# A causal attention kernel: broadcast of reciprocals placed amid the next tile's transfers, part of the light transfers asked for by ScalarE

### What does this kernel compute?

```python
xn = _layernorm(x)                                  # x: (2, 1024, 512)
q = rmsnorm((xn @ Wq.T) by head, q_norm_w)          # 32 heads of 128
k = rmsnorm((xn @ Wk.T) by head, k_norm_w)          # 8 heads of 128
v = xn @ Wv.T                                       # 8 heads of 128
scores = q . k / sqrt(128) + slope[head] * (key - query), -1e30 above the diagonal
s = (softmax(scores) @ v) @ Wo.T
g = silu((silu(xn @ w_gate.T) * (xn @ w_up.T)) @ w_down.T)   # inner width 1376
out = x + s * g
```

### What does the change do?

Four things are done at once. SyncE asks for the broadcast of a tile's reciprocals (`rec_home`) not behind that tile's own 16 transfers, but in the middle of those of the next tile; `rec_out` becomes two semaphores for it. Of the 16 transfers of tiles 0 to 3 and 7, four (`k == 3`) are asked for by ScalarE (`send_probs`), near the start of the next step, and twelve by SyncE. `LANDS_LATE` goes: in every step the first four high and low halves of the probabilities come near the start, and what remains of the low halves comes before the last `turn_blocks` of the step. Step 4 makes its first three score chunks ahead of the projection, as steps 5 to 7 did, and `high_k`/`low_k` of the next unit's first tile come a little earlier.

```diff
@@ -53,7 +53,6 @@
 BLOCKS, SQUARE = 4, 32
 LAG = 2
 HIGH_SLOTS = 4
-LANDS_LATE = range(LAG, LAG + 3)
 HOMES = 2 * TILES - 1
 HOME_AT = [HOMES - 1 - i if i % 2 else 0 for i in range(TILES)]
 PER_TURN = BLOCKS * BLOCKS * 16
@@ -151,7 +150,7 @@
         qk_high, qk_low = sem("qk_high"), sem("qk_low")
         probs_turned = sem("probs_turned")
         probs_high, probs_low = sem("probs_high"), sem("probs_low")
-        rec_done, rec_out = sem("rec_done"), sem("rec_out")
+        rec_done, rec_out = sem("rec_done"), [sem("rec_out0"), sem("rec_out1")]
         weighed, att_scaled = sem("weighed"), sem("att_scaled")
         att_high, att_split = sem("att_high"), sem("att_split")
         out_proj, y_added = sem("out_proj"), sem("y_added")
@@ -205,7 +204,16 @@
             chunks = G * HEAD_CHUNKS[i] if i < TILES else 0
             if first or not chunks:
                 return 0, 0, chunks
-            return (SBANKS, 2 * SBANKS, chunks) if i > HT else (0, SBANKS, chunks)
+            return (SBANKS, 2 * SBANKS, chunks) if i >= HT else (0, SBANKS, chunks)
+
+        def sent_by_act(i, k):
+
+            return k == BLOCKS - 1 and i in (TILES - 1, *range(HT))
+
+        def block_of(i, a, b):
+
+            homes = pT_lo[:, HOME_AT[i]:HOME_AT[i] + i + 1, :].bitcast(F32).rearrange("p j (a n) -> p j a n", a=BLOCKS)
+            return homes[b * SQUARE:(b + 1) * SQUARE, :, a], by_chunk[i % 2][a * SQUARE:(a + 1) * SQUARE, 0:i + 1, b]
 
         def early(t):
 
@@ -266,30 +274,31 @@
                 alone(rec_done, t)
                 if t > 2:
                     alone(rec_back[slot], (t - 1) // 2 * 16)
-                sp.dma_start(rec_out_at[slot].rearrange("g p -> p g"), rec[:, i % 2, :], allow_slow_non_contiguous=True).then_inc(rec_out, 16)
-
-            def turn_probs(U, i):
+                sp.dma_start(rec_out_at[slot].rearrange("g p -> p g"), rec[:, i % 2, :], allow_slow_non_contiguous=True).then_inc(rec_out[slot], 16)
+
+            def rec_home(U, i):
+
+                t = tile(U, i)
+                slot = t % 2
+                alone(rec_out[slot], (t + 1) // 2 * 16)
+                if t > 2:
+                    alone(att_split, t - 2)
+                sp.dma_start(att[i % 2][:, :], rec_out_at[slot:slot + 1].rearrange("a g p -> a (g p)").to_broadcast([P, G * P])
+                             ).then_inc(rec_back[slot], 16)
+
+            def turn_probs(U, i, first):
 
                 t = tile(U, i)
                 alone(probs_turned, t * G)
                 if t > 2:
                     alone(weighed, homes_free(U, i))
-                homes = pT_lo[:, HOME_AT[i]:HOME_AT[i] + i + 1, :].bitcast(F32).rearrange("p j (a n) -> p j a n", a=BLOCKS)
                 for a in range(BLOCKS):
+                    if a == BLOCKS // 2 and not (first and i == 0):
+                        rec_home(U - (i == 0), (i - 1) % TILES)
                     for k in range(BLOCKS):
-                        b = (a + k) % BLOCKS
-                        sp.dma_start(homes[b * SQUARE:(b + 1) * SQUARE, :, a], by_chunk[i % 2][a * SQUARE:(a + 1) * SQUARE, 0:i + 1, b]
-                                     ).then_inc(probs_back[t % 2], 16)
-
-            def rec_home(U, i):
-
-                t = tile(U, i)
-                slot = t % 2
-                alone(rec_out, t * 16)
-                if t > 2:
-                    alone(att_split, t - 2)
-                sp.dma_start(att[i % 2][:, :], rec_out_at[slot:slot + 1].rearrange("a g p -> a (g p)").to_broadcast([P, G * P])
-                             ).then_inc(rec_back[slot], 16)
+                        if not sent_by_act(i, k):
+                            to, what = block_of(i, a, (a + k) % BLOCKS)
+                            sp.dma_start(to, what).then_inc(probs_back[t % 2], 16)
 
             for b in range(B):
                 def loads(U, i, last):
@@ -319,8 +328,9 @@
                 def attention(U, first, last):
                     for i in range(TILES):
                         rec_away(U, i)
-                        turn_probs(U, i)
-                        rec_home(U, i)
+                        turn_probs(U, i, first)
+                        if last and i == TILES - 1:
+                            rec_home(U, i)
                         loads(U, i, last)
 
                 def load_chunk(c, k, half):
@@ -584,6 +594,17 @@
                 act.wait_ge(att_scaled, U * TILES + i - LAG)
                 act.activation(attT_hi[:, :], att[(i - LAG - 1) % 2][:, :], ACT.Copy).then_inc(att_high, 1)
 
+            def send_probs(U, i):
+                t = tile(U, i)
+                act.wait_ge(probs_turned, t * G)
+                if t > 2:
+                    act.wait_ge(weighed, homes_free(U, i))
+                for a in range(BLOCKS):
+                    for k in range(BLOCKS):
+                        if sent_by_act(i, k):
+                            to, what = block_of(i, a, (a + k) % BLOCKS)
+                            act.dma_start(to, what).then_inc(probs_back[t % 2], 16)
+
             def high_o(U, part, used):
                 if part == 0:
                     act.wait_ge(o_in, (U + 1) * 16)
@@ -625,6 +646,8 @@
                 def step(U, i, first, last):
                     if not (first and i <= LAG):
                         high_att(U, i)
+                    if i <= TILES and not (first and i == 0):
+                        send_probs(U - (i == 0), (i - 1) % TILES)
                     N, n = U + (i + 1) // TILES, (i + 1) % TILES
                     V, p = U - (i < LAG), (i - LAG) % TILES
                     ahead, between, chunks = parts_of(i, first)
@@ -637,10 +660,9 @@
                             if n:
                                 high_k(N, n, first)
 
-                    if i not in LANDS_LATE:
-                        for j in highs[:HIGH_SLOTS]:
-                            high_probs(V, p, j)
-                        highs = highs[HIGH_SLOTS:]
+                    for j in highs[:HIGH_SLOTS]:
+                        high_probs(V, p, j)
+                    highs = highs[HIGH_SLOTS:]
                     for h in heads[:ahead // 2]:
                         exp(U, i, h)
                     heads = heads[ahead // 2:]
@@ -659,10 +681,6 @@
                             high_w(U + 1, c)
                     if not first:
                         turned()
-                    if i in LANDS_LATE:
-                        for j in highs:
-                            high_probs(V, p, j)
-                        highs = []
                     if next_w:
                         for c in range(2, DC):
                             high_w(U + 1, c)
@@ -675,10 +693,10 @@
                         for j in highs:
                             high_probs(V, p, j)
                         highs = []
+                    if i == TILES - 1 and not last:
+                        high_k(U + 1, 0, False)
                     for h in heads[-1:]:
                         exp(U, i, h)
-                    if i == TILES - 1 and not last:
-                        high_k(U + 1, 0, False)
                     if first and i == 0 and U == 0:
                         for t in range(HT, HT + 2):
                             high_x(0, t)
@@ -820,7 +838,7 @@
                 t = tile(U, i)
                 dve.wait_ge(exped, t * G)
                 if t > 2:
-                    dve.wait_ge(rec_out, (t - 2) * 16)
+                    dve.wait_ge(rec_out[t % 2], (t - 1) // 2 * 16)
                 dve.reciprocal(rec[:, i % 2, :], row_sum[:, i % 2, :]).then_inc(rec_done, 1)
 
             def low_probs(U, i, j):
@@ -918,10 +936,9 @@
                     V, p = U - (i < LAG), (i - LAG) % TILES
                     lows = [] if i >= TILES + LAG or first and i < LAG else list(range(p + 1))
                     heads = list(range(G)) if chunks else []
-                    if i not in LANDS_LATE:
-                        for j in lows[:HIGH_SLOTS]:
-                            low_probs(V, p, j)
-                        lows = lows[HIGH_SLOTS:]
+                    for j in lows[:HIGH_SLOTS]:
+                        low_probs(V, p, j)
+                    lows = lows[HIGH_SLOTS:]
                     if first and i == 0:
                         early_norms(tile(U, 2))
                     if first and i == 1 and U == 0:
@@ -936,36 +953,28 @@
                         low_q(N, n, first and n)
                         if n:
                             low_k(N, n, first)
-                    if i in LANDS_LATE:
-                        for j in lows[:2]:
-                            low_probs(V, p, j)
-                        lows = lows[2:]
                     if not (first and i <= LAG):
                         if first and i == LAG + 1:
                             dve.wait_ge(y_free, b + 1)
                             dve.memset(y[:, TILES - LAG - 1:TILES, :], 0.0).then_inc(y_zero, 1)
                             dve.wait_ge(y_zero, b + 1)
                         add_y(U, i, first)
```

(16 more changed lines are left out.)

### What does the profiler show before the change?

How to read it: one execution, slowest core, us unless ns; L and a number is a source line. 1 busy time by engine, 2 the same in 40 slices (tenths; PEclk the granted TensorE clock), 3 DMA queues, 4 the chain that set the end, 5 groups by cost and what they waited for, 6 DMA issues and landing times.

```text
span 2421.3 us, 36949 instructions
## 1 busy us (share of the span) xinstructions
PE 2231.1 (92%) x10928; PEld 1858.2 (77%) x10928; DVE 1792.2 (74%) x3788; ACT 1331.3 (55%) x3700; POOL 810.4 (33%) x2053
## 2 busy tenths in 40 slices
PE   5889989999999999899988999999999999998998
PEld 5677877877777777678876777777787888776887
DVE  5787869797979797932457888888888888887132
ACT  3555656565656565543345565656565666654333
POOL 1323333333333333234514132423242434231443
PEclk9999999999999999899999999999999999999999
DMA  2685948585858695843317759485858686858232
GB/s 92 117 118 92 143 74 135 110 127 108 136 98 131 107 125 107 141 111 134 131 41 131 103 106 131 100 137 107 129 106 130 106 131 120 117 102 144 93 103 104
DMA packets 432681, 277.08 MB, mean 114 GB/s; under 512 B 104672, under 2 KB 399712, under 8 KB 428512
## 3 DMA queue, kind: packets, MB, share of 16 engines
q1 hardware_dynamic: 432480, 274.72, 62.6%
HBM read 119.12 MB, written 4.46 MB: 51 GB/s over the span
## 4 chain that ended last, share of the span: by engine, by line
PE 51%; SPq 20%; DVE 9%; issue 7%; DMA 5%; POOL 5%; ACT 5%; ACTq 0%; DVEq 0%; POOLq 0%
SPq L281 19%; PE out_ps L410 9%; PE out_ps L422 7%; PE score_ps L396 5%; PE score_ps L484 5%; PE qkv_ps L484 5%; PE even_ps L373 3%; PE qkv_ps L373 3%; DMA pT_lo<-probs 3%; POOL qkv_lo L1067 3%; PE third_ps L396 3%; PE even_ps L500 2%; DVE probs L817 2%; DVE probs L806 2%; DVE pT_lo L829 2%
## 5 line engine op out<-in xcount | busy, mean ns | idle before, releaser
L829 DVE TENSOR_TENSOR pT_lo<-pT_lo,pT_hi 128x512 fp32r<-128x512 f32 x576 | 374.6, 689 | 134.1 <-ACT pT_hi L580 132.5
L572 ACT ACTIVATE probs<-probs,low_min 128x896 f32<-128x896 f32 (+7 forms) x512 | 395.3, 782 | 136.1 <-DVE low_min L806 133.3
L580 ACT ACTIVATE pT_hi<-pT_lo 128x512 fp32r<-128x512 f32 x576 | 331.2, 624 | 177.7 <-PE out_ps L410 94.4
L817 DVE STREAM_TRANSPOSE probs<-probs 128x896 f32<-128x896 f32 (+7 forms) x512 | 372.3, 753 | 0.0
L1037 POOL TENSOR_SCALAR rs_x<-sq_sum 128x5 f32<-128x5 f32 x122 | 28.2, 232 | 955.6 <-ACT natural L548 953.9
L410 PE MATMUL out_ps<-pT_hi,kv_hi 128*128 128x512 f32 x576 | 242.5, 421 | 66.0 <-issue 48.7
L585 ACT ACTIVATE attT_hi<-att 128x512 fp32r<-128x512 f32 x128 | 81.0, 633 | 346.8 <-DVE att L837 342.9
L806 DVE CUSTOM_DVE_ANT_0 probs<-score_ps,rel_sb,slope 128x384 f32<-128x384 f32 (+5 forms) x352 | 204.0, 590 | 51.6 <-DMA pT_lo<-probs 36.9
L410 PE MATMUL out_ps<-pT_hi,kv_lo 128*128 128x512 f32 x576 | 232.0, 403 | 0.0
L410 PE MATMUL out_ps<-pT_lo,kv_hi 128*128 128x512 f32 x576 | 231.7, 402 | 0.0
L396 PE MATMUL score_ps<-kv_hi,qT_hi 128*128 128x384 f32 (+5 forms) x512 | 179.9, 351 | 54.7 <-DVE low_min L806 51.4
(11 more groups left out here) (201 smaller groups left out, 6092.4 us busy)
## 6 DMA issues: line engine op xcount, KB each, us to landing
qkv_raw<-w_ffn_dram SPq DMA_DIRECT2D x44, 768.0 KB, 4.4
att<-rec_out_at SPq DMA_DIRECT2D x128, 256.0 KB, 4.8
pT_lo<-probs SPq DMA_DIRECT2D x256, 128.0 KB
pT_lo<-probs SPq DMA_DIRECT2D x256, 112.0 KB
pT_lo<-probs SPq DMA_DIRECT2D x256, 96.0 KB
qkv_raw<-w_qkv_dram SPq DMA_DIRECT2D x15, 1536.0 KB
pT_lo<-probs SPq DMA_DIRECT2D x256, 80.0 KB
o_raw<-w_o_dram SPq DMA_DIRECT2D x16, 1024.0 KB, 8.9
```

The lines of the kernel that those rows point to most:

```text
L572: act.activation(row, row, ACT.Exp, scale=-1.0, bias=low_min[:, i % 2, h, HEAD_CHUNKS[i] - 1:HEAD_CHUNKS[i]], accum_out=row_sum[:, i % 2, ...
L580: act.activation(pT_hi[:, (U * TURNS + n) % HIGH_SLOTS, :], home(i, j).bitcast(F32), ACT.Copy).then_inc(probs_high, 1)
L817: dve.transpose(row, row).then_inc(probs_turned, 1)
L829: dve.tensor_tensor(out=home(i, j), in0=home(i, j).bitcast(F32), in1=pT_hi[:, (U * TURNS + n) % HIGH_SLOTS, :].bitcast(F32), op=ALU.subtra ...
```

### How fast was the old version?

| | |
|---|---|
| time, median of 2 runs | 2417.44 us (2409.65 to 2425.23) |
| profiled execution: its own time, its span | 2423.18 us, 2421.3 us |
| PE (TensorE matmul) busy | 2231.1 us, 92% of the span |
| DVE (VectorE) busy | 1792.2 us, 74% |
| ACT (ScalarE) busy | 1331.3 us, 55% |
| POOL (GpSimd) busy | 810.4 us, 33% |
| granted TensorE clock, mean | 0.978 |
| chain that ended last, by engine | PE 51%, SPq (SyncE's queue) 20%, DVE 9%, issue 7%, DMA 5%, POOL 5%, ACT 5% |
| q1, share of 16 DMA engines | 62.6% |

### What was predicted before the run?

TensorE, busy 92% of the span, was taken to bound the kernel. Gains of 30 (score banks), 15 (weighing) and 10 us (clock), less 20 us for ScalarE's requests, net 35 us: 2382 us, 1.5% faster, range 2340 to 2425 us.

### What happened to the run time?

Slower: a run takes 2.4% more time than it did.

The changed kernel takes 2479.77 us, median of 11 runs (2462.67 to 2497.38), beside 2421.6 us for the kernel before in 10 runs: 1.024 times as long, 95% interval 1.0207 to 1.0274.

The account below looks back on a forecast made before the run.

Parts of the forecast that it names:

- the broadcast's move: In SyncE's queue: moving it takes its wait out, but that wait was short, 0.45 us of work and no gap.
- ScalarE's requests: In ScalarE's queue: 2.6 us in each of 80 steps, 208 us, mostly filling idle time; 20 us on the path.
- The gains: On TensorE: score-bank waits fall by say 30 us, start-of-weighing waits by perhaps 15 us.
- its slack: In SyncE's queue: four of sixteen requests leave in five of eight tiles, saving 2.6 us per light tile, 13 us per unit.
- TensorE's wait for score banks: On TensorE: of 51.4 us, the 37.8 us behind the probability transfers largely go, say 30 us.
- The start of weighing: On TensorE: 48.7 us in 69 short waits, of which perhaps 15 us go as early low halves let it start.
- The clock: On TensorE: the clock, which dipped to 0.87 after a gap of 3 us, gives back some 10 us.
- The strongest way to the other side: Steps 2 to 4: early high halves head ScalarE's queue, waiting for late squares; about 2465 us; slower by over 2%: 0.08.

### Why was the prediction wrong?

The kernel became 2.4% slower, where 1.5% faster was forecast. The main cause is the new place of the broadcast of the reciprocals. Put alone into the kernel before, it costs 3.9% (2527.11 beside 2432.29 us for the kernel before on the same chip). With the broadcast put back behind the tile's own requests, the changed kernel takes 1.0097 times as long as the kernel before instead of 1.024 times (2414.47 beside 2392.31 us). The second cause is that ScalarE makes its requests ahead of the high halves of the probabilities: moved behind them, they take the ratio from 1.024 to 1.0131 (2421.56 beside 2392.31 us), and with both mended it is 1.0044 (2441.68 beside 2432.29 us).

**The step that failed: the broadcast's move was counted as free.** The prediction looked only at what the move takes out of SyncE's queue (0.45 us of work, no gap) and put no price on what it adds. The broadcast of a tile was asked for 21.5 us after the reciprocals had left, not 12.8 us (medians of 128 tiles). Where it lay on the chain that ended last it then took 7.79 to 10.98 us to land; before, it lay nowhere on that chain and landed in 4.8 us (median; the slowest 11.6 us). That it also lands later on average amid other transfers is likely, but not shown, as the profile gives no median for the changed kernel. Its reader is VectorE's scaling of the attention's output, at the head of a step, and it waited 34.2 us, where before it did not wait for it at all; with the move alone in the kernel before it waited 85.3 us. SyncE, which may not overwrite the reciprocals' slot in DRAM until the broadcast has been read from it, waited 42.1 us more at the head of its own queue and held the next tile's requests. The runs do not say how the loss divides between these two waits, and the waits do not measure it: with the high and low halves of steps 2 to 4 late again they were 15.0 and 17.9 us, and the kernel was no faster (1.0262).

The Trainium skill, "DMA: Bandwidth & Descriptors", section "Issuing engines are not separate DMA queues", says that DMAs started by ScalarE, SyncE or GpSimd run on the same 16 DMA engines and interleave. The trace agrees as far as it goes: the packets of ScalarE's requests took 7.9% of the time of the core's 16 engines, beside 64.5% for SyncE's.

**The gains were right at their source and did not arrive.** VectorE's bias was to wait for the transfers some 30 us less; it waited 31.8 us less (37.8 to 6.0 us). SyncE's queue got its slack: its waits for the next tile's reciprocals grew from 229.3 to 465.9 us. But TensorE's wait for score banks (which VectorE's bias empties), which was to fall by that much, rose from 51.4 to 57.5 us, as VectorE stood elsewhere: for high halves 131.7 us longer (132.5 to 264.2 us) and for the broadcast 34.2 us. The start of weighing (the product of the probabilities with v) was to lose 15 us of waits and gained 32 us (48.7 to 80.6 us).

**The clock took time where it was to give some.** It was to give back 10 us. In the profiled executions it went from 0.978 to 0.969, and TensorE was busy 17.3 us longer with the same matmuls, out of 39.6 us. One place shows what came before a fall: after waits of TensorE of 2.58 and 1.78 us the granted clock was 0.67 in the stretch from 545 to 550 us, part of it at the lower of its two levels (1.2 and 2.4 GHz), and the matmuls of weighing took 0.63 us there and 0.39 us behind it. The lower clock is not tied to the broadcast alone. With the broadcast put back it was 0.970 to 0.973, beside 0.981 to 0.986 for the kernel before on that chip, while TensorE's time without work, 175.4 us, was below the 190.2 us of the profile before (on another chip). So what is left of the loss there seems to go with the clock; no run isolated it.

**ScalarE's requests were sized about rightly, for a wrong reason.** The prediction put 20 of their 208 us on the path. Their place cost 1.1 points, some 26 us of 2421.6, or 0.5 points where the broadcast had been put back. That part is not their number: as many requests behind the high halves regain it. ScalarE waited 192.3 us behind its own requests, but with the halves of steps 2 to 4 late again this fell to 76.5 us and nothing was regained: unless the late halves cost what this saved, most of that wait cost nothing. That the rest, in steps 0 and 1, is what costs was not tried apart. With all requests on SyncE again and the broadcast left in its new place, the ratio was still 1.020, and VectorE's wait for the broadcast rose from 34.2 to 51.8 us: what taking the requests off ScalarE saved seems to have been lost through the other cause. The section of the Trainium skill named above also says that starting DMAs on several engines saves only the sequencer's time to start them, usually small relative to the DMA. How small it is beside these transfers no row shows, since their landings are not listed. For the queues it is not small: a request holds SyncE's queue for 0.60 us and ScalarE's for 0.62 us (medians), so the saving on one was paid by the other, where work of ScalarE's was waiting.

**The strongest way to the other side was named nearly, not rightly.** It was that the early high halves of steps 2 to 4 would wait for squares that land late. Those waits fell (ScalarE's for the transfers from 76.9 to 61.2 us), and with the halves late again the ratio stayed at 1.0262 (1.0217 to 1.0307). ScalarE's queue did hold up VectorE, but by its own requests. That this way was given about 2465 us, near the measured 2479.77 us, is luck: its mechanism did not occur. Its sum is off as well, since a quarter of 208 us on 2417.44 us makes 2469 us.

What stays open: the moved broadcast alone costs 3.9%, but with the early halves and the new score order beside it, and all requests by SyncE, the kernel is only 2.0% slower. Which of these regains the difference was not tried apart.

### What carries over to other kernels?

A transfer that is moved later must be priced at its reader, and at whoever reuses its buffers: when is it asked for, how long does it land among what is then in flight, and when is it read. An engine that is half idle can still be a costly one for requests: here placing them behind the work that others were waiting for, and not at the head of the step, regained 0.5 to 1.1 points. A sum of waits names a suspect, not its price: here two such sums fell by more than half in one run and the time stayed. A queue that runs without a pause is worth relieving only as far as the waits behind it end at the bounding engine.

### What was not expected of the hardware?

The landing of one and the same 256 KB broadcast varied widely in the kernel before: 3.0 to 11.6 us behind a tile's requests, 4.8 us in the median; in the middle of them the 18 landings on the chain took 7.79 to 10.98 us. A request on ScalarE's queue took 0.62 us in the median and up to 3.87 us, one on SyncE's 0.60 and up to 4.59 us in the same execution. The same kernel before took 2392, 2422 and 2432 us (medians) in the three sets of runs, a spread of 1.7%, most of the 2.4% in question, so that only ratios within one chip can be read. The granted clock differed with it: 0.981 to 0.986 in the runs of the fastest set, 0.973 to 0.980 in those of the slowest.
